# The key product of a gated delta scan: ScalarE scales it by the decays in the first 16 chunks

## The chip, the cores and the metric

The kernel runs on one core of a Trainium2 chip. The metric is the device time of one launch in microseconds (us). Work is issued by hand to five engines, each with a queue of its own that runs in order: TensorE (PE, matrix products, with PEld for its weight loads), VectorE (DVE), ScalarE (ACT), GpSimd (POOL) and SyncE (SP, which only starts transfers). They wait for each other by semaphores.

## The reference, cut to what matters

A graph layer (message passing over 41,250 edges, a gated update, a norm) is followed by an attention layer on 1,250 tokens in width 512: 8 heads of 64, 4 experts of which each token takes 2. Each pair of expert and head holds a 64 x 64 state that is decayed, read, corrected and read again, token by token:

```python
def step(S, x):
    qt, kt, vt, bt, gt = x
    S = S * jnp.exp(gt)[..., None, None]
    kv = jnp.einsum('bhk,ebhkv->ebhv', kt, S)
    delta = (vt[None] - kv) * bt[..., None]
    S = S + kt[None, :, :, :, None] * delta[..., None, :]
    ot = jnp.einsum('bhk,ebhkv->ebhv', qt * scale, S)
    return (S, ot)
```

Afterwards the experts' outputs are summed with the routing weights, normalised, gated and multiplied by an output matrix.

## The kernel before

The attention layer's scan works in chunks of 32 tokens, 40 of them (1,280 tokens with padding). Within a chunk the recurrence is a triangular system; its inverses are computed ahead of the scan, in two halves of 20 chunks. The first half is done before the scan. The second half (`second`, lines L1360 and L1363, a product and a sum for each column) is woven into the scan on VectorE: 14 steps ahead of it, then three a chunk (`rest`), so that it ends in chunk 15.

The 8 heads are in two halves `hh` of 4, and each chunk does both. A half lies on 128 partitions (4 groups of heads of 32 tokens) and 256 columns (4 experts of 64). One half of chunk `c` goes like this:

- `from_state` (TensorE, L982) multiplies the state by the chunk's keys, then by its queries: first 8 products into PSUM bank 0 of the half (first count of `ks_mm`), then 8 into bank 1 (second count).
- `residual` (VectorE) multiplies the key product by the decays `Gam` (L1416, PSUM to `ksd`), waits for its own result, and subtracts it from the values (L1419, `ksd` to `resid`).
- `queries_back` (ScalarE, L680) copies the query product out of PSUM, in four operations of 64 columns, each scaled by a decay per partition. GpSimd sums the four (`sum_queries`, L474 and L476).
- `solve` (TensorE, L999) multiplies the residual by the inverses; `update` (VectorE, L1425) scales that by `bDC` into `ups`, and leaves the unscaled product in PSUM for `update_back` (ScalarE, L689), which copies it into `usb` and waits for `up_ok`, so for L1425.
- `add_to_state` (TensorE, L1013) multiplies the keys by `ups`; it waits for `up_ok` and for `qs_ok`. `decay_state` (GpSimd, L462) has decayed the state meanwhile; `new_state` (VectorE, L1431) adds both.
- `attend` (TensorE, L1030) and `output` (VectorE, L1438) give the chunk's output, one chunk late.

The order of the queues is written out by hand. VectorE, for chunk `c`: `residual(c, 0)`, `new_state(c - 1, 1)`, `output(c - 1, 0)`, a step of the inverses, `update(c, 0)`, `residual(c, 1)`, `new_state(c, 0)`, a step of the inverses, `output(c - 1, 1)`, `update(c, 1)`, a step of the inverses. ScalarE: `update_back(c - 1, 1)`, `queries_back(c, 0)`, `stage_next` (L664, the next chunk's keys and queries), `update_back(c, 0)`, `queries_back(c, 1)`. GpSimd alternates `sum_queries` and `decay_state`. SyncE loads the inverses, keys and values and attention blocks for two chunks at a time, each after TensorE's last use of the buffer; the second half of the inverses is stored after the loads that follow chunk 15, and the loads for chunk 20 and on wait for it.

VectorE's first 20 chunks and ScalarE's first 4 are written out with constant chunk numbers, the rest are loops whose chunk number is a register.

Of the kernel before, what the change touches and what calls it, by code (L numbers as in the profile page):

```python
# [9 lines left out]
ALU = mybir.AluOpType  # L10
ACT = mybir.ActivationFunctionType
# [25 lines left out]
NC = 40  # L37
# [5 lines left out]
X = 4  # L43
# [3 lines left out]
EARLY = 5  # L47
FIRST = NC // 2
AHEAD = 7
BESIDE = 8  # L50
LATER = {4 + 3 * k: EARLY + 1 + k for k in range(4)}
LATE_ROOT = 13
# [33 lines left out]
def build(nc, io):  # L86
    with ExitStack() as ctx:
# [3 lines left out]
        def sem(name):  # L91
            return ctx.enter_context(nc.semaphore(name))

        psum = ctx.enter_context(nc.psum_tensor("psum", [128, 8, 512], F32))
# [14 lines left out]
        def carve(spec):  # L109
            out, at = {}, 0  # L110
            for name, rows, n in spec:
                out[name] = arena[0:rows, at:at + n]
                at += n
            assert at <= ARENA, at
            return out
# [27 lines left out]
        f = carve([("kqT", 128, 4 * NC * 2 * C), ("wq", 128, KC * D), ("wv", 128, KC * D), ("wg", 128, KC * D),  # L143
                   ("wk", 128, KC * D), ("wo", 128, KC * D), ("dbuf", 128, 2720),
                   ("gw", 128, NC * 24), ("norms", 128, 2 * TT * H)])
# [16 lines left out]
        Gam, bDC, wGam = (dec[:, k * 320:(k + 1) * 320].rearrange("p (c n) -> p c n", c=NC) for k in range(3))  # L162
# [17 lines left out]
        def take(base, at, n):  # L180
            return base[:, at:at + n]
# [18 lines left out]
        resid, ksd, ups = (take(wreg, 1536 + 512 * k, 512) for k in range(3))  # L200
# [16 lines left out]
        for name, shape in (("mx", [TT]), ("lg", [TT, X]), ("p", [TT, X]), ("gt", [TT, X, X]), ("eq", [TT, X, X])):  # L217
            n = int(np.prod(shape))
# [5 lines left out]
        for k, name in enumerate(("a", "b", "ax", "eb", "y")):  # L224
# [16 lines left out]
            "sm_mm", "ab_pre", "ab_ok", "gw_ok", "gw_in", "v_st0", "v_st1", "wo_ok",  # L241
            "dec_mm", "dec_ok", "rg_ok", "wd_ok", "kk_mm", "kk_rd", "at1_ok", "d_mm", "e_ok", "eb_ok", "lt_ok", "at_ok", "lt_st0", "lt_st1", "at_st0", "at_st1",
            "l_in0", "l_in1", "x_ok", "x_st", "x_in0", "x_in1", "kv_in0", "kv_in1", "a_in0", "a_in1", "kqs", "q_sum", "wgam_ok", *(f"{x}{hh}" for x in ("ks_mm", "qs_ok", "r_ok", "u_mm", "u_ok", "up_ok", "su_mm", "sd_ok", "s_ok", "o_mm") for hh in range(2)),
            "o_ok0", "o_ok1", "g_st", "g_in", "cn_a", "cn_b", "core_ok", "cT_mm", "cT_ok", "out_mm", "out_ok", "out_st0", "zeros", "x1_st", "x1_in", "inv", "dve2", "bn_std", "bn_pre")}
        landed = [sem(f"landed{k}") for k in range(PGN)]
        block = ctx.enter_context(nc.Block())

        def passes(eng):

            eng.wait_ge(S["pass_ok"], 1)  # L250
            return eng.value_load(npass[0:1, 0:1], min_val=0, max_val=(N + W - 1) // W)
# [3 lines left out]
        def _(sp):  # L255
# [107 lines left out]

            for t in range(BESIDE):
                values_gates_out(t)
# [9 lines left out]
            for q in range(2):  # L375
                load_inverses(q, q)
            for t in range(BESIDE, TT):
                values_gates_out(t)
# [121 lines left out]
        def _(act):  # L500
# [22 lines left out]
            n = passes(act)  # L523
# [115 lines left out]
            for c in range(NC):  # L639
# [5 lines left out]
                n = c - LATE_ROOT - 5  # L645
# [26 lines left out]
            def queries_back(c, q, hh, n):  # L672

                act.wait_ge(S[f"ks_mm{hh}"], c * 2 + 2)
                if n >= 2:
                    act.wait_ge(S["q_sum"], c * 4 + (2 * hh - 6))
                act.sem_inc(S["gather_go"], 1)
                for e in range(X):
                    g_ = hh * X + e
                    ins = nc.scalar.activation(qss[q][:, g_ * 64:(g_ + 1) * 64], psum[:, 4 * hh + 1, e * 64:(e + 1) * 64], ACT.Copy,  # L680
                                               scale=wGam[:, bass.ds(c, 1), g_:g_ + 1].rearrange("p c n -> p (c n)"))
                ins.then_inc(S[f"qs_ok{hh}"], 1)

            def update_back(c, q, hh, n):

                act.wait_ge(S[f"up_ok{hh}"], c + 1)
                if n >= 2:
                    act.wait_ge(S[f"o_mm{hh}"], c - 1)
                nc.scalar.activation(usb[q][:, hh * 256:(hh + 1) * 256], psum[:, 4 * hh + 2, 0:256], ACT.Copy).then_inc(S[f"u_ok{hh}"], 1)  # L689

            def chunk(c, q, n, more=True):

                if n >= 1:
                    update_back(c - 1, 1 - q, 1, n - 1)
                queries_back(c, q, 0, n)
                if n >= 1 and more:
                    stage_next(c, q)
                update_back(c, q, 0, n)
                queries_back(c, q, 1, n)

            act.wait_ge(S["wgam_ok"], 1)
            for q in range(2):
                stage_keys(q, q)
            for c in range(4):
                chunk(c, c % 2, c)
            with act.Fori(2, NC // 2 - 1) as i:
                for q in range(2):

                    chunk(i * 2 + q, q, 4)
# [370 lines left out]
        def _(v):  # L1080
            st = Steps(v, S["dve"])
# [57 lines left out]
            n = passes(v)  # L1139
# [56 lines left out]
            st = Steps(v, S["dve2"])  # L1196
# [14 lines left out]
            for t in range(NT):  # L1211
                q = 4 * (t % 2)
# [182 lines left out]
            second = inverses(1, Steps(v, S["inv"]))  # L1395
            for _ in range(2 * AHEAD):
                next(second, None)
# [4 lines left out]
            base4 = st.n  # L1402

            def half(x, hh):
                return x[:, hh * 256:(hh + 1) * 256].rearrange("p (e v) -> p e v", e=X)

            def bank(k, hh):
                return psum[:, 4 * hh + k, 0:256].rearrange("p (e v) -> p e v", e=X)

            def per_system(x, c, hh):  # L1410
                return x[:, bass.ds(c, 1), hh * X:(hh + 1) * X].rearrange("p c n -> p (c n)")[:, :, None].to_broadcast([128, X, DK])

            def residual(c, r, i, hh):

                v.wait_ge(S[f"ks_mm{hh}"], c * 2 + 1)
                nc.vector.tensor_tensor(half(ksd, hh), bank(0, hh), per_system(Gam, c, hh), ALU.mult).then_inc(S["dve2"], 1)  # L1416
                v.wait_ge(S[f"kv_in{r // 2}"], i * 64 + 64)
                v.wait_ge(S["dve2"], c * 2 + (base4 + hh + 1))
                nc.vector.tensor_tensor(half(resid, hh), kvg[r // 2][:, r % 2, 128 + hh * DK:128 + (hh + 1) * DK][:, None, :].to_broadcast([128, X, DK]),  # L1419
                                        half(ksd, hh), ALU.subtract).then_inc(S[f"r_ok{hh}"], 1)  # L1420

# [19 lines left out]
            def chunk(i, r, first, rest=None):  # L1441
                c, q = i * 4 + r, (r - 1) % 2
                residual(c, r, i, 0)
                if not first:
                    new_state(c - 1, 1)
                    output(c - 1, q, 0)
                if rest:
                    next(rest, None)
                update(c, 0)
                residual(c, r, i, 1)  # L1450
                new_state(c, 0)
                if rest:
                    next(rest, None)
                if not first:
                    output(c - 1, q, 1)
                update(c, 1)
                if rest:
                    next(rest, None)
# [7 lines left out]
                for r in range(4):  # L1466
                    chunk(i, r, False)

            st.n = base4 + 2 * NC
            v.wait_ge(S["g_in"], 64)  # L1470

            def squares(t):
# [112 lines left out]
```

## Time and profile before

| | |
|---|---|
| median of 3 runs | 1297.69 us (1297.26 to 1302.33) |
| the profiled execution: its own time | 1302.25 us |
| its span, first to last instruction | 1300.4 us |
| mean granted TensorE clock | 0.961 of full |
| busy over the span: TensorE, VectorE, ScalarE, GpSimd | 91%, 65%, 37%, 43% |
| the scan | about 990 to 1247 us of the span |

The own time is the launch as a whole; the span is what the trace covers. Shares are averages over stages with different limits, and a busy TensorE isn't one at its peak. In rows of the trace `arena` is one large tile in SBUF that holds many named buffers (`ksd`, `resid`, `ups`, `usb`, `kvg`), `accT` another (the state, the inverses, the scaled queries), `ht` holds the second half of the inverses, and `psum` is all of PSUM; so lines tell operations apart, names don't.

### The profile page before, as it was taken

The page shows a single profiled execution, that of the slowest core. Times are in us where ns is not written, and L with a number is a line of the kernel's source. Part 1 is how long each engine was busy: PE and PEld are TensorE (multiplying, and loading weights), DVE is VectorE, ACT ScalarE, POOL GpSimd, SP SyncE. Part 2 cuts the span into 40 slices and gives each one's busy share as a digit, 9 for nine tenths or more (in the row PEclk, how much of TensorE's full clock was granted, in tenths as well). Part 3 has the DMA queues.
Part 4 walks back from the last instruction along what each step waited for, and adds up shares of the span by engine and source line. Part 5 has one row for each costly group of instructions (what it writes and reads, how often), then busy time and mean ns, then how long its engine had stood idle before and what let it go on. Part 6 is the DMA issues. An engine that isn't in the chain of part 4 may idle for free.

```text
span 1300.4 us, 25643 instructions
## 1 busy us (share of the span) xinstructions
PE 1182.2 (91%) x8142; PEld 549.5 (42%) x8142; DVE 845.6 (65%) x1522; ACT 487.4 (37%) x1044; POOL 564.6 (43%) x695
## 2 busy tenths in 40 slices
PE   6899999999999979999999999987997666899978
PEld 3333333333333334444444555554443343555544
DVE  4566666666666630354454553699998899878886
ACT  1145554545545521122131334652212223555531
POOL 1277777777777720000000002489003566667720
PEclk9999999999999989999999989989998789999989
DMA  5488888888888851300000064278428422444421
GB/s 204 140 258 259 257 262 254 277 258 256 258 258 256 260 193 77 129 0 1 1 0 1 33 193 97 50 156 197 135 73 215 86 42 50 129 92 79 80 93 65
DMA packets 213493, 186.05 MB, mean 143 GB/s; under 512 B 146111, under 2 KB 171967, under 8 KB 213410
## 3 DMA queue, kind: packets, MB, share of 16 engines
q1 hardware_dynamic: 186050, 97.48, 27.4%
q0 software_dynamic: 25920, 84.96, 21.3%
q10 hardware_dynamic: 1440, 2.62, 0.5%
q8 instruction: 38, 0.62, 0.2%
q14 instruction: 45, 0.37, 0.1%
HBM read 153.12 MB, written 31.89 MB: 142 GB/s over the span
## 4 chain that ended last, share of the span: by engine, by line
PE 53%; DVE 14%; issue 12%; DMA 12%; POOL 5%; ACT 3%; DVEq 1%; POOLq 0%; SPq 0%; ACTq 0%
DMA arena<-P_scratch,arena 10%; PE psum L839 8%; PE psum L844 8%; PE psum L769 6%; PE psum L868 4%; DVE arena L1360 4%; POOL arena L432 3%; PE psum L1013 3%; PE psum L815 3%; PE psum L1074 3%; PE psum L1030 3%; PE psum L744 3%; PE psum L982 3%; DVE xt L1363 2%; PE psum L999 2%
## 5 line engine op out<-in xcount | busy, mean ns | idle before, releaser
L432 POOL DMA_INDIRECT arena<-P_scratch,arena x324 | 310.2, 958 | 109.2 <-issue 91.5
L769 PE MATMUL psum<-arena 128*128 128x512 f32 x648 | 313.8, 620 | 18.4 <-DVE arena L1161 17.2
L1161 DVE TENSOR_TENSOR arena<-psum,arena 128x512 f32<-128x512 f32 x324 | 219.0, 690 | 147.0 <-DMA arena<-P_scratch,arena 125.2
L529 ACT ACTIVATE arena<-arena 128x512 f32<-128x512 f32 x324 | 202.0, 629 | 214.0 <-DVE arena L1161 206.2
L769 PEld LDWEIGHTS psum<-arena 128*128 128x128 f32 x648 | 114.2, 192 | 219.2 <-DVE arena L1161 122.0
L438 POOL MEMSET accT<- 128x5120 f32 x1 | 4.4, 4364 | 321.4 <-DMA arena<-GW_scratch 321.4
L462 POOL TENSOR_TENSOR arena<-accT,arena 128x512 f32<-128x512 f32 x79 | 96.9, 1226 | 95.2 <-DVEq L1401 79.3
L868 PE MATMUL psum<-arena,hT 128*128 128x512 f32 x280 | 125.4, 607 | 2.9 <-ACT arena L653 2.9
L839 PE MATMUL psum<-arena 128*128 128x512 f32 x240 | 108.0, 593 | 0.6 <-ACT arena L548 0.6
L844 PE MATMUL psum<-arena,hT 128*128 128x512 f32 x240 | 107.9, 593 | 0.0
L782 PE MATMUL psum<-arena 128*32 128x512 f32 x648 | 86.3, 605 | 2.4 <-ACT arena L529 2.4
L868 PEld LDWEIGHTS psum<-arena,hT 128*128 128x128 f32 x280 | 54.0, 196 | 69.3 <-issue 65.9
L689 ACT ACTIVATE arena<-psum 128x256 f32<-128x256 f32 x80 | 30.7, 383 | 140.5 <-DVE arena L1425 140.5
L1013 PE MATMUL psum<-arena 32*64 32x256 f32 x632 | 55.8, 420 | 26.8 <-DVE arena L1425 16.2
L999 PE MATMUL psum<-arena,accT 64*64 64x64 f32 x1280 | 57.1, 232 | 22.8 <-issue 21.6
L680 ACT ACTIVATE accT<-psum,arena 128x64 f32<-128x64 f32 x320 | 74.0, 315 | 4.7 <-PE psum L982 3.3
L844 PEld LDWEIGHTS psum<-arena,hT 128*128 128x128 f32 x240 | 45.7, 190 | 57.3 <-issue 57.3
L839 PEld LDWEIGHTS psum<-arena 128*128 128x128 f32 x240 | 45.0, 190 | 54.3 <-issue 53.0
L474 POOL TENSOR_TENSOR arena<-accT 128x128 f32<-128x128 f32 x80 | 38.5, 481 | 66.9 <-ACT accT L680 44.0
L1215 DVE TENSOR_TENSOR arena<-psum,accT 128x1024 f32<-128x1024 f32 x10 | 12.2, 1225 | 78.6 <-PE psum L844 78.6
L999 PEld LDWEIGHTS psum<-arena,accT 64*64 64x64 f32 x1280 | 49.1, 145 | 26.5 <-issue 26.3
L1030 PEld LDWEIGHTS psum<-arena,accT 64*64 64x64 f32 x1280 | 45.9, 140 | 33.5 <-issue 33.5
(206 smaller groups left out, 1567.3 us busy)
## 6 DMA issues: line engine op xcount, KB each, us to landing
arena<-ea_T SPq DMA_DIRECT2D x27, 768.0 KB, 6.0
arena<-P_scratch,arena POOLq DMA_INDIRECT x324, 3.9
X_scratch<-xt SPq DMA_DIRECT2D x2, 2560.0 KB, 9.3
KV_scratch<-arena SPq DMA_DIRECT2D x20, 256.0 KB, 3.0
L_scratch<-arena SPq DMA_DIRECT2D x20, 256.0 KB, 3.7
A_scratch<-arena SPq DMA_DIRECT2D x20, 256.0 KB, 4.5
arena<-KV_scratch SPq DMA_DIRECT2D x80, 64.0 KB, 2.0
accT<-X_scratch SPq DMA_DIRECT2D x80, 64.0 KB, 2.2
```

Source lines behind the costliest of these rows:

```text
L432: nc.gpsimd.indirect_dma_start(pg[:, k % PGN, :], None, P_dram, bass.IndirectOffsetOnAxis(ap=srci[:, k:k + 1], axis=0)).then_inc(landed[k ...
L462: nc.gpsimd.tensor_tensor(sdec4[:, :, hh], state4[:, :, hh], GamC[:, :, bass.ds(c, 1), hh * X:(hh + 1) * X].rearrange("p s c n -> p s (c n ...
L529: nc.scalar.activation(rl[:, k % RLN, :], pg[:, k % PGN, :], ACT.Relu).then_inc(S["relu_ok"], 1)
L769: nc.tensor.matmul(psum[:, k % RB, :], ea[:, k // LAST % 2, (k % LAST) * TP:(k % LAST + 1) * TP], a["w1e"], start=True, stop=True).then_in ...
L782: nc.tensor.matmul(psum[W * j:W * j + W, 4, :], oh[:, b % 2, k - b * BODY, :], rl[:, k % RLN, :], start=(u % GT == 0), stop=(u == last), s ...
L839: m = nc.tensor.matmul(psum[0:TP, q + g_, :], aggT[:, k, rows_], wih[:, k, g_ * D:(g_ + 1) * D], start=(k == 0), stop=(g_ == 2 and k == KC ...
L844: m = nc.tensor.matmul(psum[0:TP, q + g_ + (g_ == 2), :], hT[:, k, rows_], whh[:, k, g_ * D:(g_ + 1) * D], start=(g_ == 2 and k == 0), sto ...
L868: m = nc.tensor.matmul(psum[:, VRING[n % 4] if n >= 0 else proj_bank(m_), :], hT[:, k, t * 128:(t + 1) * 128], proj[w][:, k, :], start=(k ...
L999: m = nc.tensor.matmul(psum[rows_, 4 * hh + 2, e * 64:(e + 1) * 64], xbd[r // 2][rows_, r % 2, g_, :], resid[rows_, g_ * 64:(g_ + 1) * 64] ...
L1013: m = nc.tensor.matmul(psum[64 * h2:64 * h2 + 64, 4 * hh + s_, 256:512], kvg[r // 2][rows_, r % 2, hh * 64:hh * 64 + 64], ups[rows_, hh * ...
L1030: m = nc.tensor.matmul(psum[rows_, 4 * hh + 3, 0:64], abd[r // 2][rows_, r % 2, g_, :], usb[r % 2][rows_, g_ * 64:(g_ + 1) * 64], start=(e ...
L1161: nc.vector.tensor_tensor(pg[:, slot, :], psum[:, k % RB, :], pg[:, slot, :], ALU.add)\
```

## The change

In chunks 0 to 15 (`SHARED = 16`) VectorE's multiplication by `Gam` goes. A new function `keys_scaled` on ScalarE does it in four operations of 128 x 64, with the decay of each expert and partition as its scale, from PSUM into the same `ksd`. It waits for the key product, and for the subtraction of the chunk before, which reads the same buffer, and counts `k_sc`. VectorE's subtraction waits for `k_sc`. On ScalarE the new call stands ahead of `queries_back` in each half, so behind `update_back(c - 1, 1)` in half 0 and behind `update_back(c, 0)` in half 1. ScalarE's first 16 chunks are now written out, and its loop runs over chunks 16 to 37. From chunk 16 on all is as before, with VectorE's count of its own results corrected by the 32 that are gone.

```diff
--- before.py
+++ after.py
@@ -47,6 +47,7 @@
 EARLY = 5
 FIRST = NC // 2
 AHEAD = 7
+SHARED = 16
 BESIDE = 8
 LATER = {4 + 3 * k: EARLY + 1 + k for k in range(4)}
 LATE_ROOT = 13
@@ -241,7 +242,7 @@
             "sm_mm", "ab_pre", "ab_ok", "gw_ok", "gw_in", "v_st0", "v_st1", "wo_ok",
             "dec_mm", "dec_ok", "rg_ok", "wd_ok", "kk_mm", "kk_rd", "at1_ok", "d_mm", "e_ok", "eb_ok", "lt_ok", "at_ok", "lt_st0", "lt_st1", "at_st0", "at_st1",
             "l_in0", "l_in1", "x_ok", "x_st", "x_in0", "x_in1", "kv_in0", "kv_in1", "a_in0", "a_in1", "kqs", "q_sum", "wgam_ok", *(f"{x}{hh}" for x in ("ks_mm", "qs_ok", "r_ok", "u_mm", "u_ok", "up_ok", "su_mm", "sd_ok", "s_ok", "o_mm") for hh in range(2)),
-            "o_ok0", "o_ok1", "g_st", "g_in", "cn_a", "cn_b", "core_ok", "cT_mm", "cT_ok", "out_mm", "out_ok", "out_st0", "zeros", "x1_st", "x1_in", "inv", "dve2", "bn_std", "bn_pre")}
+            "o_ok0", "o_ok1", "g_st", "g_in", "cn_a", "cn_b", "core_ok", "cT_mm", "cT_ok", "out_mm", "out_ok", "out_st0", "zeros", "k_sc", "x1_st", "x1_in", "inv", "dve2", "bn_std", "bn_pre")}
         landed = [sem(f"landed{k}") for k in range(PGN)]
         block = ctx.enter_context(nc.Block())
 
@@ -681,6 +682,16 @@
                                                scale=wGam[:, bass.ds(c, 1), g_:g_ + 1].rearrange("p c n -> p (c n)"))
                 ins.then_inc(S[f"qs_ok{hh}"], 1)
 
+            def keys_scaled(c, hh):
+
+                act.wait_ge(S[f"ks_mm{hh}"], c * 2 + 1)
+                if c:
+                    act.wait_ge(S[f"r_ok{hh}"], c)
+                for e in range(X):
+                    g_ = hh * X + e
+                    ins = nc.scalar.activation(ksd[:, g_ * 64:(g_ + 1) * 64], psum[:, 4 * hh, e * 64:(e + 1) * 64], ACT.Copy, scale=Gam[:, c, g_:g_ + 1])
+                ins.then_inc(S["k_sc"], 1)
+
             def update_back(c, q, hh, n):
 
                 act.wait_ge(S[f"up_ok{hh}"], c + 1)
@@ -688,22 +699,26 @@
                     act.wait_ge(S[f"o_mm{hh}"], c - 1)
                 nc.scalar.activation(usb[q][:, hh * 256:(hh + 1) * 256], psum[:, 4 * hh + 2, 0:256], ACT.Copy).then_inc(S[f"u_ok{hh}"], 1)
 
-            def chunk(c, q, n, more=True):
+            def chunk(c, q, n, more=True, shared=False):
 
                 if n >= 1:
                     update_back(c - 1, 1 - q, 1, n - 1)
+                if shared:
+                    keys_scaled(c, 0)
                 queries_back(c, q, 0, n)
                 if n >= 1 and more:
                     stage_next(c, q)
                 update_back(c, q, 0, n)
+                if shared:
+                    keys_scaled(c, 1)
                 queries_back(c, q, 1, n)
 
             act.wait_ge(S["wgam_ok"], 1)
             for q in range(2):
                 stage_keys(q, q)
-            for c in range(4):
-                chunk(c, c % 2, c)
-            with act.Fori(2, NC // 2 - 1) as i:
+            for c in range(SHARED):
+                chunk(c, c % 2, c, shared=True)
+            with act.Fori(SHARED // 2, NC // 2 - 1) as i:
                 for q in range(2):
 
                     chunk(i * 2 + q, q, 4)
@@ -1412,10 +1427,14 @@
 
             def residual(c, r, i, hh):
 
-                v.wait_ge(S[f"ks_mm{hh}"], c * 2 + 1)
-                nc.vector.tensor_tensor(half(ksd, hh), bank(0, hh), per_system(Gam, c, hh), ALU.mult).then_inc(S["dve2"], 1)
-                v.wait_ge(S[f"kv_in{r // 2}"], i * 64 + 64)
-                v.wait_ge(S["dve2"], c * 2 + (base4 + hh + 1))
+                if isinstance(c, int) and c < SHARED:
+                    v.wait_ge(S[f"kv_in{r // 2}"], i * 64 + 64)
+                    v.wait_ge(S["k_sc"], c * 2 + (hh + 1))
+                else:
+                    v.wait_ge(S[f"ks_mm{hh}"], c * 2 + 1)
+                    nc.vector.tensor_tensor(half(ksd, hh), bank(0, hh), per_system(Gam, c, hh), ALU.mult).then_inc(S["dve2"], 1)
+                    v.wait_ge(S[f"kv_in{r // 2}"], i * 64 + 64)
+                    v.wait_ge(S["dve2"], c * 2 + (base4 - 2 * SHARED + hh + 1))
                 nc.vector.tensor_tensor(half(resid, hh), kvg[r // 2][:, r % 2, 128 + hh * DK:128 + (hh + 1) * DK][:, None, :].to_broadcast([128, X, DK]),
                                         half(ksd, hh), ALU.subtract).then_inc(S[f"r_ok{hh}"], 1)
 
@@ -1466,7 +1485,7 @@
                 for r in range(4):
                     chunk(i, r, False)
 
-            st.n = base4 + 2 * NC
+            st.n = base4 + 2 * (NC - SHARED)
             v.wait_ge(S["g_in"], 64)
 
             def squares(t):
```

## Rows read from the trace of the kernel before

**Rows 1.** The page's part 1: busy us, share of the span, instructions, for each engine.

```profile
PE 1182.2 (91%) x8142; PEld 549.5 (42%) x8142; DVE 845.6 (65%) x1522; ACT 487.4 (37%) x1044; POOL 564.6 (43%) x695
```

**Rows 2.** Busy time by stretch: us; then each engine's busy us; clock, DMA.

```profile
core 0: us, PE busy (x) PEld busy (x) DVE busy (x) ACT busy (x) POOL busy (x), PEclk, DMA share, GB/s
...
1013.81:1121.84 108.03, 75.13 (x1468) 45.32 (x1463) 99.59 (x169) 36.42 (x143) 66.65 (x78) 0.87 0.28 51
1121.84:1245.00 123.16, 115.55 (x2704) 71.37 (x2688) 101.50 (x242) 68.95 (x264) 85.09 (x144) 1.00 0.51 113
```

**Rows 3.** Groups by line, 950 to 1220 us: busy, mean ns, idle before.

```profile
L680 ACT ACTIVATE accT<-psum,arena 128x64 f32<-128x64 f32 x277 | 64.2, 315 | 4.5 <-PE psum L982 3.3 <-issue 0.6
```

**Rows 4.** Timeline of chunk 4: start us, us, engine, line, operation, tiles.

```profile
1032.23 0.42 DVE L1425 TENSOR_TENSOR arena<-psum,arena 128x256 f32<-128x256 f32 x1
...
1032.77 0.38 ACT L689 ACTIVATE arena<-psum 128x256 f32<-128x256 f32 x1 [3.24 <-DVE arena L1425]
...
1032.92 0.66 PE L1013 MATMUL psum<-arena 32*64 32x256 f32 x8 [1.08 <-DVE arena L1425]
1033.05 0.92 ACT L680 ACTIVATE accT<-psum,arena 128x64 f32<-128x64 f32 x4
1033.09 0.43 DVE L1419 TENSOR_TENSOR arena<-arena 128x256 f32<-128x256 f32 x1
...
1033.64 0.69 DVE L1431 TENSOR_TENSOR accT<-arena,psum 128x512 f32<-128x512 f32 x1
...
1034.11 0.46 POOL L474 TENSOR_TENSOR arena<-accT 128x128 f32<-128x128 f32 x1 [1.01 <-ACT accT L680]
1034.24 1.58 DVE L1363 TENSOR_TENSOR ht<-ht,arena 128x1190 f32<-128x1190 f32 x1
...
1035.96 1.04 POOL L462 TENSOR_TENSOR arena<-accT,arena 128x512 f32<-128x512 f32 x1
1036.00 0.42 DVE L1425 TENSOR_TENSOR arena<-psum,arena 128x256 f32<-128x256 f32 x1
1036.33 1.94 DVE L1360 TENSOR_TENSOR arena<-ht 128x1200 f32<-128x1200 f32 x1
...
1036.81 0.93 ACT L680 ACTIVATE accT<-psum,arena 128x64 f32<-128x64 f32 x4
...
1038.30 0.42 DVE L1416 TENSOR_TENSOR arena<-psum,arena 128x256 f32<-128x256 f32 x1
...
1038.83 0.42 DVE L1419 TENSOR_TENSOR arena<-arena 128x256 f32<-128x256 f32 x1
```

**Rows 5.** Timeline of VectorE alone, chunks 5, 14 and 15.

```profile
1039.18 0.68 DVE L1431 TENSOR_TENSOR accT<-arena,psum 128x512 f32<-128x512 f32 x1
...
1041.34 0.42 DVE L1425 TENSOR_TENSOR arena<-psum,arena 128x256 f32<-128x256 f32 x1
...
1043.47 0.69 DVE L1431 TENSOR_TENSOR accT<-arena,psum 128x512 f32<-128x512 f32 x1 [0.84 <-PE psum L1013]
1044.07 1.40 DVE L1360 TENSOR_TENSOR arena<-ht 128x1200 f32<-128x1200 f32 x1
...
1115.46 0.42 DVE L1425 TENSOR_TENSOR arena<-psum,arena 128x256 f32<-128x256 f32 x1
...
1116.86 0.69 DVE L1431 TENSOR_TENSOR accT<-arena,psum 128x512 f32<-128x512 f32 x1
...
1118.29 0.41 DVE L1425 TENSOR_TENSOR arena<-psum,arena 128x256 f32<-128x256 f32 x1
...
1119.59 0.42 DVE L1416 TENSOR_TENSOR arena<-psum,arena 128x256 f32<-128x256 f32 x1
```

**Rows 6.** Timelines: VectorE in chunk 2; ScalarE and VectorE near 616 us.

```profile
1013.81 0.42 DVE L1425 TENSOR_TENSOR arena<-psum,arena 128x256 f32<-128x256 f32 x1 [2.23 <-PE psum L999]
...
616.12 0.63 ACT L564 ACTIVATE arena<-arena 128x512 f32<-128x512 f32 x1 [1.49 <-DVE arena L1223]
...
616.78 0.69 DVE L1226 TENSOR_TENSOR arena<-ht,arena 128x512 f32<-128x512 f32 x1 [0.69 <-ACT arena L564]
```

## The prediction

> **What bounds the kernel now.** I read the page first, to see that no engine but TensorE is near full over the whole span: VectorE is busy for 65% of it, ScalarE for 37% [rows 1]. The edit touches only the scan, so the share that counts is that of the scan's stretch. I cut it with the busy-time table at starts of `update(c, 0)`. Between chunk 2 and chunk 15, 108.03 us, VectorE is busy 99.59 us and ScalarE 36.42; the rest of the scan takes 123.16 us for nearly twice the chunks, with TensorE busy 115.55 [rows 2]. So while the second half of the inverses is woven in (three big operations a chunk, L1360 and L1363), VectorE sets the pace; later TensorE's round does, and the edit doesn't reach there.
>
> A busy engine can still wait on somebody, so next I read the timeline of chunk 4 [rows 4]. Call T the start of `update(c, 0)` (L1425 at 1032.23) and U that of `update(c, 1)` (1036.00). From U come the third big operation, then `residual(5, 0)` as L1416 at 1038.30 and L1419 at 1038.83; here VectorE is back to back and nothing else decides. From T the picture is another one. L1425, L1416 and L1419 follow at once, but the new state L1431 at 1033.64 also needs TensorE's L1013, which starts only when L1425 has ended and runs from 1032.92 to 1033.58. The distance from T to L1431, 1.41 us, is L1425, TensorE's product and the way back; L1416 lies in the shadow of that product. I took this distance for the 14 chunks 2 to 15: eight have 1.38 to 1.41, of which chunk 4 is the first [rows 4] and chunk 14 the last but one [rows 5]; one has 1.55; three have 1.87 or 1.88, where TensorE ran at its half clock (the granted clock averages 0.87 in this stretch and 1.00 after it [rows 2]); chunk 5 has 2.13, with a shown wait of 0.84 for L1013 [rows 5]; and chunk 2 has 2.05.
>
> **The change, half 0.** It takes L1416 off VectorE. L1419 may start when the third big operation is done, so the step from L1416 to L1419 is saved, 0.53 us (1038.30 to 1038.83 [rows 4]), if ScalarE's product is there by then. I price the four key operations as the four query operations L680, of the same shape and source: 0.92 us for four at 315 ns each [rows 3, 4], so one starts every 0.20 us and the next work 0.80 after the first. They take the place at which L680 stands today, 0.81 after U (1036.81). With 0.03 us from ScalarE's end to VectorE's start (616.75 to 616.78 [rows 6]) the product is usable at 0.81 + 0.92 + 0.03 = 1.76 us after U. The big operation covers that while it is long: 1036.00 to 1038.30 is 2.30 us. It shrinks as the inverses end: before chunk 15 the distance is 1.30 (1118.29 to 1119.59 [rows 5]). Where it is 1.76 or more the gain is 0.53; below, it is the distance plus 0.53 less 1.76. That is 0.53 for nine chunks (3 to 10 and 12), and 0.42, 0.39, 0.26 and 0.07 for chunks 11, 13, 14 and 15 (distances 1.65, 1.62, 1.49, 1.30). Sum: 4.77 + 1.14 = 5.91 us gained.
>
> **The change, half 1.** Here the order of the two queues matters. ScalarE has `update_back(c, 0)`, which waits for L1425 at T, and `keys_scaled(c, 1)` stands behind it. VectorE's next instruction after L1425 is now L1419 of `residual(c, 1)`, and it waits for exactly that product. A new wait comes in: L1425, across to ScalarE, copy L689 (T + 0.54), four products from T + 0.82 [rows 4], back. L1419 starts at T + 0.82 + 0.92 + 0.03 = T + 1.77, where it stood at T + 0.86. Behind it on VectorE stand L1431, the second big operation, an output and `update(c, 1)`; TensorE's `solve(c, 1)` waits too, but its product is only wanted after the big operation. L1419 to L1431 is 0.35 us or a little less where nothing else is late (1038.83 to 1039.18 [rows 4, 5]; I take 0.34), so T to L1431 becomes 2.11 us, whatever TensorE's clock. Against the old distances the eight lose 0.70 to 0.73, together 5.69; the one of 1.55 loses 0.56; the three of 1.87 or 1.88 lose 0.71 together; chunk 5 nothing and chunk 2 0.06. Sum: 7.02 us lost.
>
> **Chunks 0 and 1** change nothing. In chunk 2 VectorE stands idle for 2.23 us before L1425 at 1013.81 [rows 6], while TensorE's solve waits for a load of inverses that was issued at a time of its own. Up to there the edit brings about +0.4 (the first product has no cover), +0.06 and +0.71 in half 1, and twice -0.53: +0.1 us, inside that idle time. Without it, it would cost the 0.1. The loads before chunk 20 hang on a store issued behind chunk 15's work, so the shift of chunk 15 reaches the end.
>
> **GpSimd.** Nothing is added to it, but its times shift against VectorE's. The big operation of 1036.33 lasts 1.94 us instead of the 1.40 of one of the same size at 1044.07, and L462 ends at 1037.00 [rows 4, 5]: it stood still until then. The Trainium skill's page "SBUF — State Buffer", section "SBUF: two separate sides", calls this pair of ports an exclusive lock for the whole instruction against VectorE's operations with two SBUF inputs; the trace agrees in these two rows. Now the queries of half 1 start 0.80 us later, and L474 at about T + 0.82 + 0.80 + 0.92 + 0.14 = T + 2.68 (0.14 is 1033.97 to 1034.11). The second big operation wants to start 0.60 after L1431, at T + 2.71, and is held till L474's end at T + 3.14. Today L474 ends 0.33 into the big operation of 1034.24 and this costs 0.18 (1.58 against 1.40); 0.43 would cost 0.28. In the four chunks with TensorE at half clock it costs nothing today (1044.07). Extra over chunks 3 to 15: 9 x 0.10 + 4 x 0.28 = 2.0 us. The bounds are a relief of 0.18 a chunk, 2.3 us, if the big operation gets in first and nothing else moves, and a loss of one whole L462 a chunk, 1.04 us, 13.5 in all, if VectorE newly lands behind it. I take 2.0, because L474 is the operation next in time.
>
> **Sum:** -5.91 + 7.02 + 2.0 = +3.1 us. The profiled execution took 1302.25 us (span 1300.4 and 1.85 around it), 4.6 above the median of 1297.69, so its own sum is 1305.4; carried to the median it is 1300.8 us. A measurement of this kernel tells a change of some 0.5%, 6.5 us, from none.
>
> **Rivals.**
> 1. *Faster, VectorE's work alone counts.* If every removed L1416 of chunks 3 to 15 gave its full step in both halves, the gain would be 26 x 0.53 = 13.8 us: 1283.9. For it: 99.59 of 108.03 us busy. Against it: half 1's product would have to be ready before T, and the queue's order forbids that. 4 in 100. A milder form: TensorE at half clock in nearly all chunks, so that T to L1431 is 2.1 anyway before and after, and GpSimd in relief: the gain is 5.9 to 8.2 us, 1289.5 to 1291.8. Against it: eight of 14 distances say full clock. 8 in 100.
> 2. *Slower, the port.* L1416 read PSUM and stood between the third big operation and L1419. Without it, two users of the shared pair follow each other directly, and GpSimd has lost a place to get in; an L1419 or the first big operation may then wait for L462. At half an L462 in each of 13 chunks, 6.8 us, the sum is 1.1 + 6.8 = 7.9, 1305.6; at a whole one 1.1 + 13.5 = 14.6, 1312.3. It decides from 0.42 us a chunk on. For it: the 0.54 and 0.18 held today. Against it: VectorE's new idle time after T, 1.77 - 0.42 = 1.35 us a chunk, in which GpSimd runs free. 20 in 100. By the page's rule alone a blocked operation may wait for one whole instruction of the other engine, which is this rival's upper end.
> 3. *The edit doesn't do what it says.* Its condition is on a chunk number that is a constant in the first 20 chunks, so it takes effect in 16; no chance is given.
>
> **How the numbers follow.** The forecast has 68 in 100 and spans 1294 to 1304.5, rival 1 has 12, rival 2 20. Range: 1293.5 to 1307.5, the upper end inside rival 2, the lower just above rival 1. Faster by over 0.5% (below 1291.2): 4 + 4 and 2 for the forecast's edge, 10. Slower (above 1304.2): 20. Same: 70.
>
> **What would show it.** In the new profile T to L1431 is near 2.1 us in every chunk below 16, with some 1.35 us of idle time before half 1's L1419 put down to ScalarE; half 0's L1419 starts at the third big operation's end until chunk 10; and the 24 chunks after are as before. I am wrong if half 1's L1419 doesn't wait, if the big operations or L1419 stretch by over 0.42 us a chunk in sum, or if TensorE's granted clock falls below 1.00 in the later scan.

## The result, and the profile after

The changed kernel takes 1304.0 us in the median of 5 runs (1302.02 to 1306.58), the kernel before 1298.96 in the same comparison. The ratio is 1.0041 with an interval of 1.0027 to 1.0055, so +5.3 us (3.5 to 7.1). That is slower, and within the 0.5% that the prediction calls the same. The forecast was +3.1.

The span and the busy times on the page after, against [rows 1]:

```profile
span 1299.9 us, 25593 instructions
...
PE 1187.6 (91%) x8142; PEld 549.6 (42%) x8142; DVE 836.1 (64%) x1490; ACT 511.0 (39%) x1172; POOL 562.1 (43%) x695
```

VectorE has lost 9.5 us of work and ScalarE has gained 23.6. The busy-time table of the two stretches that answer to [rows 2] (cut again at starts of `update(c, 0)`, from chunk 2's to chunk 15's, which the text calls chunks 2 to 15, and then the rest):

```profile
1011.52:1121.85 110.33, 78.14 (x1452) 46.23 (x1456) 90.71 (x144) 56.44 (x247) 65.71 (x78) 0.86 0.30 54
1121.85:1244.50 122.65, 115.57 (x2708) 71.47 (x2696) 101.18 (x242) 69.78 (x269) 85.41 (x145) 1.00 0.50 114
```

From chunk 2's `update(c, 0)` to chunk 15's VectorE is busy 8.9 us less than before, and the stretch is 2.30 us longer, 110.33 for 108.03. So the engine that set the pace now waits. In the changed kernel the lines have moved: L1444 is `update` (L1425 before), L1438 the subtraction (L1419), L1450 the new state (L1431), L692 is `keys_scaled`, L700 `update_back` (L689), L681 `queries_back` (L680), L475 the first sum of queries on GpSimd (L474), L1375 and L1378 the big operations. The timeline of chunk 4, against [rows 4]:

```profile
1029.85 0.42 DVE L1444 TENSOR_TENSOR arena<-psum,arena 128x256 f32<-128x256 f32 x1
1030.31 0.38 ACT L700 ACTIVATE arena<-psum 128x256 f32<-128x256 f32 x1 [2.45 <-DVE arena L1444]
1030.59 0.92 ACT L692 ACTIVATE arena<-psum,arena 128x64 f32<-128x64 f32 x4
...
1031.61 0.43 DVE L1438 TENSOR_TENSOR arena<-arena 128x256 f32<-128x256 f32 x1 [1.34 <-ACT arena L692]
1031.95 0.68 DVE L1450 TENSOR_TENSOR accT<-arena,psum 128x512 f32<-128x512 f32 x1
...
1032.55 1.62 DVE L1378 TENSOR_TENSOR ht<-ht,arena 128x1190 f32<-128x1190 f32 x1
...
1034.35 0.41 DVE L1444 TENSOR_TENSOR arena<-psum,arena 128x256 f32<-128x256 f32 x1
1034.68 1.93 DVE L1375 TENSOR_TENSOR arena<-ht 128x1200 f32<-128x1200 f32 x1
...
1035.07 0.92 ACT L692 ACTIVATE arena<-psum,arena 128x64 f32<-128x64 f32 x4
...
1036.65 0.43 DVE L1438 TENSOR_TENSOR arena<-arena 128x256 f32<-128x256 f32 x1
...
1036.99 0.68 DVE L1450 TENSOR_TENSOR accT<-arena,psum 128x512 f32<-128x512 f32 x1
```

T is 1029.85. The subtraction starts at T + 1.76, behind ScalarE's four products, which end at 1031.51, and after 1.34 us of idle time; the new state follows at T + 2.10, where it was at 1.41. U is 1034.35: here the subtraction starts at 1036.65, as the third big operation ends at 1036.61, with ScalarE's product long done at 1035.99. That distance, 2.30, is the one at which L1416 started before. All waits of VectorE on `keys_scaled` together:

```profile
DVE arena L1438 <- ACT arena L692: 24.8, 20, 2.1
```

Sixteen of the twenty are half 1's, one a chunk. The others are chunk 0's first product and three late chunks of half 0, where the big operation has become too short to cover; before chunk 15 (U, that of chunk 14, is 1118.64):

```profile
1118.64 0.41 DVE L1444 TENSOR_TENSOR arena<-psum,arena 128x256 f32<-128x256 f32 x1
1118.97 0.95 DVE L1375 TENSOR_TENSOR arena<-ht 128x150 f32<-128x150 f32 x1
1120.42 0.42 DVE L1438 TENSOR_TENSOR arena<-arena 128x256 f32<-128x256 f32 x1 [0.50 <-ACT arena L692]
```

The two first profiles can't be compared as they stand, though: that of before has a pause of TensorE in chunk 2 that the other has not (told at the end). Each kernel was therefore profiled once more, and neither of the second pair has the pause.

> The kernel before once more, for its profile: is the pause of 2.8 us inside TensorE's solve of chunk 2, which the first profile shows, there in every execution? If it belongs to the execution, the way from the last big operation ahead of the scan to update(2, 0) is 21.2 us here instead of 23.4; if it belongs to the program, 23.4 again.

> The changed kernel once more, for its profile, with the same question: 22.3 us to update(2, 0) without the pause in its first profile. If the pause belongs to the execution it may show here, 24 to 25 us; the 14 distances from update(c, 0) to the new state must be 2.10 us again.

The scan is measured here from the end of the last big operation ahead of it to its last update. In three stretches, to chunk 2's first update, to chunk 15's and to the last one, first before:

```profile
988.65:1010.00 21.35, 13.61 (x256) 7.42 (x256) 18.49 (x29) 6.56 (x27) 12.61 (x16) 0.84 1.01 195
1010.00:1117.54 107.54, 73.81 (x1451) 44.19 (x1456) 99.66 (x169) 36.40 (x143) 67.38 (x79) 0.87 0.31 56
1117.54:1241.28 123.74, 117.37 (x2756) 72.88 (x2742) 103.33 (x246) 70.14 (x268) 85.78 (x146) 1.00 0.49 113
```

The same of the changed kernel:

```profile
989.85:1011.68 21.83, 16.62 (x256) 9.20 (x256) 15.99 (x25) 10.54 (x46) 13.33 (x16) 0.69 1.01 196
1011.68:1122.01 110.33, 74.93 (x1450) 45.05 (x1456) 90.70 (x143) 56.45 (x247) 65.72 (x78) 0.91 0.29 54
1122.01:1246.26 124.25, 117.35 (x2756) 72.83 (x2742) 102.67 (x245) 70.63 (x272) 86.10 (x147) 1.00 0.49 112
```

Both scans are now free of the pause: 252.63 and 256.41 us, +3.78. Of this +0.48 arises ahead of chunk 2, +2.79 in chunks 2 to 15, +0.73 in chunk 15's own half 1 (4.83 to 5.56 from its update to the next chunk's), and -0.22 in the 24 chunks after. The pause belongs to the execution: with it the way to chunk 2 was 23.43 in the first profile of before, and without it 21.35. The first profile of the change, also without the pause, has 22.33 there and 257.06 in the whole scan, so against the unpaused scan of before the change costs 3.8 to 4.4 us. TensorE's granted clock in that first stretch also differs, 0.84 before and 0.69 after, so the +0.48 may not be the edit's alone.

### The profile page after: what moved, and what is told of

Same layout as the page of the kernel before. It is cut to its first block, busy times and chain, and to the rows that moved or that the text cites. A ratio compares the mean times of both kernels' runs of the same rounds, so it can differ in the third digit from the quotient of the medians.

```text
span 1299.9 us, 25593 instructions
## 1 busy us (share of the span) xinstructions
PE 1187.6 (91%) x8142; PEld 549.6 (42%) x8142; DVE 836.1 (64%) x1490; ACT 511.0 (39%) x1172; POOL 562.1 (43%) x695
## 3 DMA queue, kind: packets, MB, share of 16 engines
q10 hardware_dynamic: 1440, 2.62, 0.5%
## 4 chain that ended last, share of the span: by engine, by line
PE 50%; DMA 15%; DVE 15%; issue 10%; POOL 5%; ACT 3%; SPq 1%; DVEq 1%; POOLq 0%; ACTq 0%
DMA arena<-P_scratch,arena 13%; PE psum L854 8%; PE psum L859 8%; DVE arena L1375 4%; PE psum L883 4%; PE psum L1028 3%; PE psum L784 3%; PE psum L1045 3%; PE psum L830 3%; PE psum L1089 3%; PE psum L759 3%; POOL arena L433 3%; PE psum L997 3%; DVE xt L1378 2%; DVE arena L1176 2%
## 5 line engine op out<-in xcount | busy, mean ns | idle before, releaser
L463 POOL TENSOR_TENSOR arena<-accT,arena 128x512 f32<-128x512 f32 x79 | 90.2, 1142 | 80.9 <-DVEq L1416 79.9
L700 ACT ACTIVATE arena<-psum 128x256 f32<-128x256 f32 x80 | 30.7, 383 | 118.2 <-DVE arena L1444 118.2
L681 ACT ACTIVATE accT<-psum,arena 128x64 f32<-128x64 f32 x320 | 75.0, 330 | 0.8
L475 POOL TENSOR_TENSOR arena<-accT 128x128 f32<-128x128 f32 x80 | 36.9, 462 | 85.3 <-ACT accT L681 49.2
L1045 PEld LDWEIGHTS psum<-arena,accT 64*64 64x64 f32 x1280 | 46.1, 140 | 34.3 <-issue 34.3
L997 PE MATMUL psum<-accT,arena 64*32 64x256 f32 x1280 | 59.0, 422 | 1.5 <-ACT arena L665 1.4
```

The source lines that it names most:

```text
L463: nc.gpsimd.tensor_tensor(sdec4[:, :, hh], state4[:, :, hh], GamC[:, :, bass.ds(c, 1), hh * X:(hh + 1) * X].rearrange("p s c n -> p s (c n ...
L997: m = nc.tensor.matmul(psum[at_:at_ + 32, 4 * hh + w_, 0:256], kqs[q][64 * h2:64 * h2 + 64, 2 * hh + s_, 1 - w_, :], state[64 * h2:64 * h2 ...
L1045: m = nc.tensor.matmul(psum[rows_, 4 * hh + 3, 0:64], abd[r // 2][rows_, r % 2, g_, :], usb[r % 2][rows_, g_ * 64:(g_ + 1) * 64], start=(e ...
```

## The experiments

All ratios are against the kernel before, with their intervals.

**Half 0 alone, and half 1 alone.** The shared branch is taken for one half only:

```diff
-                if isinstance(c, int) and c < SHARED:
+                if isinstance(c, int) and c < SHARED and hh in HALVES:
```

and likewise for the calls on ScalarE. For `HALVES = (0,)`:

> Only half 0's product goes to ScalarE in chunks 0 to 15; half 1 stays on VectorE. My theory (half 0 pays, half 1 costs): 5.9 us of gain from the third big operation's end, less up to 1 us in chunks 0 and 1 where nothing covers the first product, so -5 to -6 us, ratio 0.9955. The port theory (L1419 right behind a big operation collides with GpSimd): the gain is eaten, -1 to +3 us, ratio 0.999 to 1.002, and the first big operation stretches by over 0.4 us a chunk. The distance from update(c, 0) to the next new state stays at 1.4 us.

For `HALVES = (1,)`:

> Only half 1's product goes to ScalarE. My theory: VectorE waits 1.35 us before half 1's subtraction, update(c, 0) to the new state becomes 2.10 us, +7.0 us, and the second big operation stretches by some 0.1 to 0.2 for another 1 to 2: +8 to +9 us, ratio 1.0065. The port theory: this half is mild, +2 to +5 us, and the cost of the change sits in half 0.

Measured: half 0 alone 0.9952 (0.9934 to 0.9969), -6.2 us; half 1 alone 1.0092 (1.0067 to 1.0117), +12.0 us (8.7 to 15.2), which is more than the +8 to +9 expected; the two make +5.8, and the change +5.3. VectorE's timeline of half 0 alone, chunk 7 (L1445 `update`, L1436 the product, L1439 the subtraction, L1451 the new state):

```profile
1057.40 0.42 DVE L1445 TENSOR_TENSOR arena<-psum,arena 128x256 f32<-128x256 f32 x1
...
1058.80 0.69 DVE L1451 TENSOR_TENSOR accT<-arena,psum 128x512 f32<-128x512 f32 x1
...
1061.03 0.41 DVE L1445 TENSOR_TENSOR arena<-psum,arena 128x256 f32<-128x256 f32 x1
...
1063.27 0.42 DVE L1439 TENSOR_TENSOR arena<-arena 128x256 f32<-128x256 f32 x1
```

T to the new state is 1.40, as before, and behind U the subtraction comes at 2.24, without L1436 and without any lengthening of its own (0.42). Half 1 alone, chunk 4 (same lines, L1379 the second big operation):

```profile
1034.74 0.42 DVE L1445 TENSOR_TENSOR arena<-psum,arena 128x256 f32<-128x256 f32 x1
1036.50 0.42 DVE L1439 TENSOR_TENSOR arena<-arena 128x256 f32<-128x256 f32 x1 [1.34 <-ACT arena L693]
1036.85 0.68 DVE L1451 TENSOR_TENSOR accT<-arena,psum 128x512 f32<-128x512 f32 x1
1037.44 1.62 DVE L1379 TENSOR_TENSOR ht<-ht,arena 128x1190 f32<-128x1190 f32 x1
...
1041.54 0.42 DVE L1436 TENSOR_TENSOR arena<-psum,arena 128x256 f32<-128x256 f32 x1
```

T to the new state is 2.11, and L1436 is still there behind U. From chunk 2's update to chunk 15's these two take 101.28 and 116.87 us, against 107.54 and 108.03 in the two profiles of before: -6.3 to -6.8 and +8.8 to +9.3. Their sum is +2.1 to +3.1, and the change has +2.3 to +2.8. So the parts add, and the port theory (rival 2: VectorE and GpSimd hold each other up, and half 0 pays for it) is refuted: half 0 gains all that the forecast gave it. Chunk 15's own half 1 adds 0.75 to half 1's loss (5.57 us to the next first update for 4.81 and 4.83), so its profile shows +9.6 to +10.1; the rest of the +12.0 isn't located.

**ScalarE's order.** The change, with the product of half 1 ahead of the copy:

```diff
-                update_back(c, q, 0, n)
                 if shared:
                     keys_scaled(c, 1)
+                update_back(c, q, 0, n)
```

> The change with ScalarE's keys_scaled(c, 1) ahead of update_back(c, 0), so that it no longer stands behind a copy that waits for VectorE. My theory (the place in the queue is the cause): no wait before half 1's subtraction, update(c, 0) to new state back at 1.4 us as TensorE's product alone sets it, half 0's gain stays: -5 to -6 us, ratio 0.9955, like half 0 alone. Theory of length (four operations of 0.92 us are too long wherever they stand): the wait shrinks only by the copy's 0.28 and the sum stays above 0, +1 to +3 us.

Measured: 0.9972 (0.9956 to 0.9988), -3.6 us. The turn of sign confirms the place in the queue as the cause. The expected -5 to -6 was too much for the median, though the scan of the profile is 247.50, 5.1 below the 252.63. Timeline of chunk 7 (T 1054.50; the view begins inside the group of four L692 and shows three):

```profile
1054.10 0.71 ACT L692 ACTIVATE arena<-psum,arena 128x64 f32<-128x64 f32 x3
1054.50 0.42 DVE L1444 TENSOR_TENSOR arena<-psum,arena 128x256 f32<-128x256 f32 x1
1054.61 1.03 POOL L463 TENSOR_TENSOR arena<-accT,arena 128x512 f32<-128x512 f32 x1
1054.92 1.01 DVE L1438 TENSOR_TENSOR arena<-arena 128x256 f32<-128x256 f32 x1
...
1055.90 0.69 DVE L1450 TENSOR_TENSOR accT<-arena,psum 128x512 f32<-128x512 f32 x1
```

The three products shown start at 1054.10, before T, and the subtraction no longer waits for them at 1054.92. But it lasts 1.01 us instead of 0.42: GpSimd's L463 runs from 1054.61 to 1055.64 and the subtraction ends 0.29 after that. So here, where GpSimd's work was due anyway, the holding-up of rival 2 does occur. It costs nothing, since the new state starts at T + 1.40, as in half 0 alone, where TensorE's product sets that distance.

The expectation of no wait holds in 5 of the 14 chunks 2 to 15 only. In the others (2 to 4 and 10 to 15) half 1's subtraction still waits 0.33 to 1.43 us for the four products. In chunk 15 they start at T + 0.44, as soon as TensorE has the key product, end 0.93 later, and the subtraction comes at T + 1.47 and the new state at T + 1.81. The loss is gone on the whole even so: the distances from T to the new state in chunks 2 to 14 sum to 21.23 us, where the two profiles of before have 21.16 and 20.50 and the two of the change 27.47 and 27.50. Half 0's subtraction waits up to 0.97 us in the late chunks and lasts 1.13 and 1.15 us in two early ones, and the stretch of chunks 2 to 15 is 102.31 us for the 101.28 of half 0 alone.

The same order with half 1 alone:

> Only half 1's product on ScalarE, and ahead of update_back(c, 0). If the place in the queue causes half 1's cost, the loss of half 1 alone (1.0092) vanishes to 0 to +2 us, ratio 1.0000 to 1.0015: VectorE saves L1416 in the shadow of TensorE's product and gains nothing. If ScalarE's length causes it, some +4 us or more stay, ratio 1.003 or above.

Measured: 0.9994 (0.9977 to 1.0011), -0.8 us. From 1.0092 to this, by the exchange of two calls. Taking L1416 of half 1 off VectorE is then worth nothing that the times can tell (-3.0 to +1.4 us), which fits a product that stood in the shadow of TensorE's.

**The length of the product.** One unscaled copy of 128 x 256 for the four scaled products, which leaves the decays of the key product out in chunks 0 to 15:

```diff
-                for e in range(X):
-                    g_ = hh * X + e
-                    ins = nc.scalar.activation(ksd[:, g_ * 64:(g_ + 1) * 64], psum[:, 4 * hh, e * 64:(e + 1) * 64], ACT.Copy, scale=Gam[:, c, g_:g_ + 1])
-                ins.then_inc(S["k_sc"], 1)
+                nc.scalar.activation(ksd[:, hh * 256:(hh + 1) * 256], psum[:, 4 * hh, 0:256], ACT.Copy).then_inc(S["k_sc"], 1)
```

> The change with the four scaled products of a half replaced by one unscaled copy of 128 x 256, so the decays of the key product are left out in chunks 0 to 15; only the length of ScalarE's step changes, 0.38 us for 0.92. My theory (latency: VectorE's L1425, then ScalarE's copy L689, then this step): half 1's subtraction comes at T + 0.54 + 0.28 + 0.38 + 0.03 = T + 1.23, before TensorE's product is back, so T to the new state is 1.57 (subtraction plus 0.34) instead of 2.10; the ready time of half 0 falls to U + 1.2, so its gain of 0.53 holds in all chunks: -7 + 2.5 = -3 to -5 us, ratio 0.997. If the order alone counted and not the length, it would be as slow as the change, ratio 1.003 to 1.005.

Measured: 0.9968 (0.9953 to 0.9983), -4.2 us. Chunk 4 (L1441 `update`, L690 the copy, L1435 the subtraction, L1447 the new state):

```profile
1028.62 0.42 DVE L1441 TENSOR_TENSOR arena<-psum,arena 128x256 f32<-128x256 f32 x1
...
1029.36 0.38 ACT L690 ACTIVATE arena<-psum 128x256 f32<-128x256 f32 x1
...
1029.84 0.42 DVE L1435 TENSOR_TENSOR arena<-arena 128x256 f32<-128x256 f32 x1 [0.79 <-ACT arena L690]
...
1030.18 0.68 DVE L1447 TENSOR_TENSOR accT<-arena,psum 128x512 f32<-128x512 f32 x1
```

T + 1.22 and T + 1.56, as the sum of latencies said, so the new state is still 0.15 later than the 1.41 of before. Half 1's loss thus takes both, the place and the length: behind `update_back` the short step is back nearly when TensorE is, and the long one isn't.

**A cover for the wait.** The change, with VectorE's second big operation moved into the wait:

```diff
                 update(c, 0)
+                if rest:
+                    next(rest, None)
                 residual(c, r, i, 1)
                 new_state(c, 0)
-                if rest:
-                    next(rest, None)
```

> The change with VectorE's second big operation moved in front of residual(c, 1), into the time of the wait. My theory: the wait of 1.35 us is covered wholly by an operation of 1.4 us until chunk 11 or so; update(c, 0) to update(c, 1) falls from 4.5 us to some 3.1 (then TensorE's solve sets it), or 3.5 if GpSimd's decay holds the big operation; with half 0's gain -10 to -15 us against before, ratio 0.990. The port theory: the big operation lands behind GpSimd's decay (1.04 us) in every chunk, and the gain is under 5 us, ratio 0.997.

Measured: 0.9969 (0.9953 to 0.9985), -4.0 us, nearer to the port theory's expectation than to mine. Chunk 5:

```profile
1033.99 2.08 POOL L463 TENSOR_TENSOR arena<-accT,arena 128x512 f32<-128x512 f32 x1 [0.16 <-issue]
1035.20 0.42 DVE L1444 TENSOR_TENSOR arena<-psum,arena 128x256 f32<-128x256 f32 x1
1035.54 1.79 DVE L1375 TENSOR_TENSOR arena<-ht 128x1200 f32<-128x1200 f32 x1
...
1037.37 0.42 DVE L1438 TENSOR_TENSOR arena<-arena 128x256 f32<-128x256 f32 x1
...
1038.69 0.42 DVE L1444 TENSOR_TENSOR arena<-psum,arena 128x256 f32<-128x256 f32 x1 [0.16 <-PE psum L1014]
```

L463 of GpSimd started at 1033.99 and runs till 1036.07, and the big operation of 1035.54 lasts 1.79, where one of this size takes 1.40 when nothing holds it [rows 5]; the subtraction comes at T + 2.17, the next update at T + 3.49. That is the 3.5 that the expectation gave for this case. In chunks 3, 6 and 8 it is 3.63 to 3.72, for 3.76 to 4.08 before, but in chunks 7 and 9 it is 3.83 and 3.76, for 3.62 and 3.47. Chunks 2 to 15 take 101.36 us, as with half 0 alone (101.28): the filled wait saves the loss of half 1 and no more.

The same move in the kernel before, where VectorE does its own products:

> The kernel before, with only VectorE's second big operation moved in front of residual(c, 1); nothing on ScalarE. Theory: the big operation is held by GpSimd's decay to 1.8 us, the subtraction comes at T + 2.7 and update(c, 1) at about T + 4.05 instead of T + 3.77: +3 to +5 us, ratio 1.003; the gain of the filled version then needs the product on ScalarE. Rival: filling alone is what helps, ratio 0.998 or below.

Measured: 1.0030 (1.0014 to 1.0045), +3.9 us; in chunk 4 the subtraction comes at T + 2.68 and the next update at T + 3.97. So the move by itself loses, and it is worth something only together with the product on ScalarE.

**Four more chunks.** `SHARED = 20`:

> The change with 20 shared chunks instead of 16. In chunks 16 to 19 no big operation covers ScalarE: U to the subtraction goes from 1.12 to 1.76 us and T to the new state from 1.66 to 2.10, so +1.1 us a chunk, +4.3 us on top of the change, of which the wait for loads in chunk 20 (0.6 to 1.7 us) can absorb its part: +3 to +4, ratio 1.0065 to 1.0075 against before. If VectorE's busy time were the bound there too, it would be a gain of 0.5 to 1 us a chunk, ratio 1.001 to 1.003.

Measured: 1.0062 (1.0038 to 1.0086), +8.1 us. Chunk 17, where VectorE has no big operation:

```profile
1136.26 0.42 DVE L1444 TENSOR_TENSOR arena<-psum,arena 128x256 f32<-128x256 f32 x1
1138.03 0.43 DVE L1438 TENSOR_TENSOR arena<-arena 128x256 f32<-128x256 f32 x1 [1.34 <-ACT arena L692]
1138.37 0.68 DVE L1450 TENSOR_TENSOR accT<-arena,psum 128x512 f32<-128x512 f32 x1
```

Half 0 waits the same 1.34 us behind U (1139.32 to 1141.09). The scan takes 261.18 against the 257.06 of the change's first profile, +4.1. Of this +3.8 lies between the first updates of chunks 15 and 20 (29.96 for 26.15): four times 1.1, as the latencies said, less some 0.5 that goes out of the wait for a load ahead of chunk 20. The medians of the two runs, each against before, differ by 2.8.

**A better version?** Half 0 alone without chunk 0, with the product ahead of the copy:

```diff
+                if shared and c:
+                    keys_scaled(c, 0)
                 if n >= 1:
                     update_back(c - 1, 1 - q, 1, n - 1)
-                if shared and 0 in HALVES:
-                    keys_scaled(c, 0)
```

> Half 0's product on ScalarE for chunks 1 to 15, ahead of the copy that waits for VectorE's update(c - 1, 1); chunk 0, which has no cover, and half 1 stay on VectorE. Theory: the gain of 0.53 a chunk now holds in chunks 11 to 15 too (+1.5 us of gain) and the first product's 0.4 us isn't paid: 1.5 to 2 us better than half 0 alone (0.9952), so ratio 0.994. Rival: the copy that now comes later delays what TensorE needs of it, and the gain of the late chunks is lost again: ratio 0.995 to 0.997.

Measured: 0.9950 (0.9930 to 0.9969), no better than the 0.9952 of half 0 alone; the rival's number came in. Chunks 2 to 15 take 101.93 us for 101.28. In chunks 5, 7, 9 and 11 the first big operation is longer than in half 0 alone, 1.32 to 1.52 for 1.04 to 1.40, while half 0's subtraction does come earlier in the late chunks (U + 1.49 for U + 1.78 in chunk 14). Half 0's subtraction also lasts 0.56 for 0.42 in four chunks. That the later query copies push GpSimd's sums into these operations fits, but wasn't tried by itself. Four versions with the same arithmetic beat both kernels, this one, half 0 alone, the reordered one and the filled one; half 0 alone is the simplest of the two that gain most.

## Why the prediction was right

- *What bounds the stretch:* right. VectorE is back to back from U, and TensorE's product is the bound from T. Half 1's L1416 taken off VectorE gains nothing when the calls on ScalarE are in the other order (0.9994).
- *Half 0, -5.91:* half 0 alone gave -6.3 to -6.8 in chunks 2 to 15 and -6.2 in the median. The step of 0.53 is gone in each long chunk (U to the subtraction 2.83 before, 2.30 after in chunk 4), though behind chunks 3, 5, 8 and 10 a longer third big operation takes half of it back (under *GpSimd*). The waits of 0.20, 0.33 and 0.50 ahead of chunks 13 to 15 are those of a product that is ready 1.78 after U, where 1.76 was forecast.
- *Half 1, +7.02:* right. T to the new state is 2.10 in thirteen of the chunks 2 to 15 (2.09 to 2.11), where 2.11 was forecast, and 2.22 in chunk 8. In chunks 2 to 14 these distances sum to 6.31 us more than in the first profile of before, and the forecast without chunk 15 was 6.29.
- *GpSimd, +2.0:* the sum is about right, and that is luck. The second big operation went from 1.58 to 1.62 at full clock (0.10 was forecast) and from 1.40 to 1.63 in chunk 5, at half clock (0.28 forecast). Not forecast was that the third one in such chunks goes from 1.66 to 1.94: that they lost a shift which TensorE's slowness had given them fits and wasn't tried. Over chunks 2 to 14 of the first profiles the second big operation grew by 1.49 us and the third and first together by 1.32, 2.8 in all; against this half 0's subtraction up to the new state behind it became 0.79 shorter, which wasn't forecast either. The net is the forecast's 2.0. The three terms make +2.4 for chunks 2 to 15 without chunk 15's half 1; measured were +2.30 and +2.79.
- *Chunks 0 and 1, +0.1 under cover:* the step that failed. I read the 2.23 us of idle time as a wait for a load of inverses. It is a pause of single executions, and in the second pair, without it, the same part costs +0.48. In chunk 1 T to the new state was 2.46, not 2.11.
- *Rival 2, the port:* refuted as a cost of half 0's subtraction, which is never lengthened in chunks 1 to 15 of the change (0.42 to 0.43 us). The contrary is so: before, it lasted 0.48 to 0.71 in chunks 9, 10, 14 and 15. Such lengthening appeared in the reordered version, in the one with the short copy and in the last one instead, and that of a big operation in the filled one.
- *The sum:* +3.1 forecast, +3.8 in the scans of the second pair, +5.3 in the median with 3.5 as its lower end, so the forecast lies below the interval. The last 1.5 us aren't located: the ratio's interval spans 3.6 us and the single runs of the changed kernel 4.6. In the second pair the whole spans differ by 5.4 us, of which 1.2 arises ahead of the scan, where the kernels are the same, and 0.4 behind it.

## What to carry to other kernels

Before a step moves to an idle engine, write down what stands ahead of it in that engine's queue and who waits for what comes out: here the same edit gained 6 us in one half and lost 12 in the other, and exchanging two calls took the loss away. Busy time saved under another engine's shadow is worth nothing; the gain lies where the timeline shows the engine back to back up to the removed instruction. A cover (here a big operation) has a size, and a detour of 1.76 us needs one as long in every chunk.

## What the runs showed of the hardware

TensorE's pause in the first profile of before lies inside a run of 16 products that has no semaphore in it:

```profile
1009.73 0.45 PE L999 MATMUL psum<-arena,accT 64*64 64x64 f32 x8 [1.41 <-issue]
1013.01 0.70 PE L999 MATMUL psum<-arena,accT 64*64 64x64 f32 x8 [2.82 <-issue]
```

In these 4 us the transfer queues show one packet of instructions besides the data:

```profile
q1 hardware_dynamic: 1565, 0.79, 117.7%
q8 instruction: 1, 0.02, 2.1%
```

The data transfers keep the queues full meanwhile: their packets' times add up to over 100% of the time of 16 engines. In the second profile of before the same 16 products run through, and no instruction packet appears from 1006 to 1013:

```profile
1008.12 0.75 PE L999 MATMUL psum<-arena,accT 64*64 64x64 f32 x16 [0.53 <-issue]
```

The pause also appears in the profiles of half 0 alone (3.17 us), of half 1 alone (2.62), of the filled kernel before (2.94) and of the last version (4.54), each with such a packet between 1009 and 1013, and in neither of those of the change. Two more have a short break at the same product, the reordered change (0.59) and half 1 in that order (0.98).

All thirteen profiles have one such packet there, and its time tells them apart. In windows of 0.1 us it stands 2.99 to 3.09 us ahead of the ninth product in all seven profiles with a pause or break (in the first of before it is at 1010.0, and the ninth product at 1013.01). In the six others it stands at 1001.1 to 1006.4, early enough: 1006.4 in the second profile of the change, whose 16 products start at 1009.70. So TensorE's code from the ninth product on came with this packet, as far as seven equal distances can show it. Why the packet is late in some executions isn't shown; that it stands behind the full data queues fits, and no run tried it. A comparison of two single profiles was off by 2 us because of it, which is nearly the change's own effect in the scan's chunks 2 to 15.

The way over ScalarE and back costs little beside its execution: of the 1.76 us from `update` to the subtraction, 0.46 pass to ScalarE's copy (VectorE's own operation takes 0.42 of them), 0.28 until the copy is out of the way, 0.92 are four products of 128 x 64, and 0.10 the way back. The forecast had 0.54 and 0.03 for the first and the last, which made up for each other. One unscaled operation of 128 x 256 takes 0.38 where four scaled ones of 128 x 64 take 0.92. Behind `update_back` this difference of 0.54 us decided whether half 1's product was back in time; no run tells what of it the four scales cost and what the four operations.
